# Reordering ScalarE, GpSimd and DVE in the attention steps of a gated cross-attention and mixture-of-experts kernel

## The chip, the cores and the metric

One core of a Trainium2 chip. The metric is the device time of one execution in microseconds (us). Engines: PE or TensorE (matrix products), DVE or VectorE, ACT or ScalarE, POOL or GpSimd, SP or SyncE (issues DMAs).

## What is computed

Two residual blocks over x, 32 sequences of 128 tokens and 128 dimensions. Cut to what matters:

```python
def _L0_xattn_ref(q, k, v, attn_mask, wq, bq, wk, bk, wv, bv, wo, bo):      # 16 heads of 8 dimensions
    scores = einsum('bhqd,bhkd->bhqk', Q, K) * scale + attn_mask + local_window_mask
    out = einsum('bhqk,bhkd->bhqd', softmax(scores), V)
    return out @ wo + bo

def _L0_ffn_ref(x, gate_w, w1, w3, w2):                                      # 8 experts, 2 per token
    probs = softmax(x @ gate_w)
    expert_weights, expert_indices = top_k(probs, 2)
    expert_weights = expert_weights / expert_weights.sum(-1)
    out = sum over experts i of ((silu(x @ w1[i]) * (x @ w3[i])) @ w2[i]) * weight of i

x = x + tanh(g_xattn) * _L0_xattn_ref(layernorm(x), ctx, ctx, mask, ...)
x = x + tanh(g_ffn) * _L0_ffn_ref(layernorm(x), ...)
```

With two experts per token the two weights follow from the odds, the exponential of the difference of the two best logits: 1 / (1 + odds) and odds / (1 + odds).

## The kernel before

It has three stages in one program. The projections come first (to about 68 us of the profile), then 32 attention steps, one for each sequence ("batch"; 68 to 271 us), then 71 expert tiles of 128 rows (to the end at 501 us). Every engine has its own instruction stream, written out by hand; streams meet only at semaphores (`wait_ge`, `then_inc`). The batches are in eight groups of four; `at.b` is the batch, `at.g` its group, `at.j` its place in the group (0 to 3). The steps of batches 0 to 7 are written out, those of 8 to 23 are a loop of two turns over eight steps, those of 24 to 31 are written out again; `at.known` is true in the parts that are written out.

In its step for batch b, TensorE (`step` of `attend_tensor`) computes the scores of b into four banks (`score`), turns the last batch's values (`turn_values`, line 898), computes the first two banks of maximum scores for batch b+3 (`score_max`, lines 845 and 829), turns the maxima of b+2 (`turn_max`, line 862), and then the first half of the values of b (`values`, line 889). The values wait for `exp_done` (ScalarE), `vst_ready` (GpSimd's `copy_v`) and `attn_ready` (DVE's `normalise` of batch b-1). The other banks, the turned output (907), the second half of the values and the projection of b-1 (913) follow.

ScalarE (`step` of `attend_scalar`): the copy of the last values, two exponentials of two banks each (`exps`, line 1019), the copy and the DMA of the maxima, the copy of the last output, the squares for a later norm. DVE (`step` of `attend_vector`): `normalise` the last output (lines 1138, 1140), take the maxima of the four banks of b+3 (line 1112, in three parts), split them (1128, 1134) around the residual of b-1 (1120). GpSimd: `copy_v` for b+1 (line 1275), at its start, behind the values of b-1.

The routing of a finished group r is spread over the four steps of the group behind it (`route(at, phase)` gives the group at `at.j == phase`). DVE chooses the two best experts in phase 1 (`choose`), takes the ranks and scales the logit gap in phase 2 (`take_ranks`, line 1180, `scale_gap`, line 1176, at the end of the step). In phase 3 ScalarE turns the gap into odds (`odds`, line 1051, waits for `gap_ready`) and normalises the second half of the group's rows (`norm_rows(r, 1)`, line 1034); DVE's `places` computes the rows' places and the two gates from the odds (`ed1`, lines 1191 and 1196). GpSimd computes `rstd2` and `shift2` in phase 2 (`route_std`), and one group later takes places and gates (`place_rows`) and scatters the rows to the experts' lists, eight indirect DMAs per group (`scatter`, line 1318), two, three, two and one in the four steps. In phase 3 it also adds the output bias to the rows of the next group (`add_bias`, line 1268); DVE's first residual of that group waits for it (`bias_added`). The last group's routing (`LAST`) runs among the first expert tiles (`late`).

Of the kernel before, what the change touches and what calls it, by code (L numbers as in the profile page):

```python
# [26 lines left out]
ALU = mybir.AluOpType  # L27
ACT = mybir.ActivationFunctionType
AX = mybir.AxisListType
# [8 lines left out]
def build(nc, x, ctx_in, mask_in, g_xattn, g_ffn, wq, bq, wk, bk, wv, bv, wo, bo, gate_w, w1, w3, w2, out):  # L38
# [6 lines left out]
    NG = B // GB  # L45
# [44 lines left out]
    with ExitStack() as stack:  # L90
# [911 lines left out]
        def attend_scalar(act, first_part):  # L1002
# [50 lines left out]
            def step(at):  # L1053
                last, ahead = at.plus(-1), at.plus(AHEAD)
                if at.is_past(1) and last.exists():
                    copy_values(last)
                if (r := route(at, 3)):
                    odds(r)
                    norm_rows(r, 1)
                if at.exists():  # L1060
                    exps(at, 0)
                if at.exists():
                    exps(at, 1)
                if at.plus(2).exists():
                    copy_max(at.plus(2))
                    load_max(at.plus(2))
                if at.is_past(1) and last.exists():
                    copy_attn(last)
                if (r := route(at, 2)):
                    norm_rows(r, 0)  # L1070
                if (r := route(at, 3)):
                    copy_choice(r)
                if at.is_past(2):
                    square(at.plus(-2))
# [31 lines left out]
        def attend_vector(dve, bias_v, split, take_gates):  # L1106
# [77 lines left out]
            def places(r, part):  # L1184


                if part == 0:
                    nc.vector.tensor_tensor(tmp[:], oh[:], rank[:].unsqueeze(1).to_broadcast(kgbe), ALU.mult)
                    nc.vector.tensor_reduce(new_oh[:], ohb[:].rearrange("p b e -> p e b"), AX.X, ALU.add)
                    dve.wait_ge(odds_ready, r.g + 1)  # L1190
                    nc.vector.tensor_scalar(ed1[:], ed[:], 1.0, None, ALU.add).then_inc(place_step, 1)
                elif part == 1:
                    dve.wait_ge(place_step, r.g * 2 + 1)
                    nc.vector.tensor_reduce(posf[:], tmp[:], AX.X, ALU.add)
                    nc.vector.tensor_tensor(oh_sum[:], oh_sum[:], new_oh[:], ALU.add).then_inc(oh_summed, 1)
                    nc.vector.reciprocal(ed1[:], ed1[:]).then_inc(place_step, 1)

            def step(at):
# [11 lines left out]
                for part, banks in enumerate((range(0, 1), range(1, 3), range(3, NB))):  # L1210
# [10 lines left out]
                    if chosen:  # L1221
                        choose(chosen, part)
                    if placed and part < 2:
                        places(placed, part)
# [10 lines left out]
            def late(t):  # L1235

                if 2 <= t <= 4:
                    choose(LAST, t - 2)
                elif t == 6:
                    take_ranks(LAST)  # L1240
                    scale_gap(LAST)
                elif t == 8:
                    for part in range(2):
                        places(LAST, part)
                elif t >= 10:
                    plan_rest(dve, t - 10)
# [17 lines left out]
        def attend_gpsimd(pool, last_part):  # L1264
# [32 lines left out]
            def place_rows(r):  # L1297

                pool.wait_ge(place_step, r.g * 2 + 2)
                stand_alone(pool)  # L1300
# [29 lines left out]
            def step(at):  # L1330
                sent = Group(at, 2)
                if at.plus(1).exists():
                    copy_v(at.plus(1))
                if (r := route(at, 2)):
                    route_std(r)
                    route_tokens(r)
                if at.known and at.b == 2:
                    padding_rows()
                if sent.exists():
                    if at.j == 0:  # L1340
                        place_rows(sent)
                    scatter(sent, (range(0, 2), range(2, 5), range(5, 7), range(7, 8))[at.j])
                if at.j == 3 and (not at.known or at.g + 1 < NG):
                    add_bias(at.g + 1)
                if at.j == 3 and sent.exists() and (not at.known or sent.g + 2 < NG):
# [447 lines left out]
```

## Time and profile before

| | us |
|---|---|
| median of 3 runs | 504.6 (504.04 to 507.6) |
| profiled execution, own time | 502.74 |
| its span in the profile | 501.0 |
| TensorE busy | 417.8 |
| DVE busy | 296.0 |
| GpSimd busy | 255.9 |
| ScalarE busy | 240.7 |

The span is that of one execution, from its first to its last instruction. Times in the rows below are us from the span's start. In a row of the timeline the first number is the start, the second the duration of the instructions that it merges (their count is behind the x), and the brackets give how long the engine had been idle before, and what ended that. Ends of matrix products are modelled.

### The profile page before, as it was taken

Reading aid. Unit: us, or ns where it says so; the run is one execution under the profiler, and the core shown is the slowest. Engines: PE = TensorE matmul, PEld = TensorE weight load, DVE = VectorE, ACT = ScalarE, POOL = GpSimd, SP = SyncE. Lnnn points to the kernel's source line nnn. Section 1 sums busy time; section 2 is a strip of 40 time slices with the busy share of each in tenths; the row PEclk is TensorE's granted clock in tenths of the full one; section 3 lists DMA queues with packets and bytes.
Section 4 is the critical chain, followed back from the end, with each engine's and each line's share of the span. In section 5 each row is a group of like instructions: output and inputs, shape, how many; then the busy total and the mean of one; then the engine's idle time right before and its main releaser. Section 6 shows DMA issues by size and latency. Waiting matters only on the chain.

```text
span 501.0 us, 14418 instructions
## 1 busy us (share of the span) xinstructions
PE 417.8 (83%) x4547; PEld 368.2 (73%) x4548; DVE 296.0 (59%) x786; ACT 240.7 (48%) x564; POOL 255.9 (51%) x312
## 2 busy tenths in 40 slices
PE   2879799987786778787676949999999999999980
PEld 2656578765665566665565948999899999999980
DVE  4876977876676575766852524684445454545430
ACT  3777236664654456464554526443344444444430
POOL 5743603235444454535354266577666655646561
PEclk9999979999898999989897979999999999999996
DMA  8945534554545445579822223333354434333225
GB/s 224 252 104 98 95 67 88 91 98 87 83 80 92 82 78 80 90 114 347 294 59 59 59 40 53 44 51 60 61 77 62 54 52 52 42 48 43 25 28 178
DMA packets 74783, 46.24 MB, mean 92 GB/s; under 512 B 8608, under 2 KB 71490, under 8 KB 74562
## 3 DMA queue, kind: packets, MB, share of 16 engines
q1 hardware_dynamic: 59072, 34.84, 32.2%
q0 software_dynamic: 12272, 8.92, 13.2%
q10 hardware_dynamic: 3392, 1.88, 1.5%
q8 instruction: 25, 0.41, 0.4%
q14 instruction: 22, 0.18, 0.1%
HBM read 18.12 MB, written 14.20 MB: 64 GB/s over the span
## 4 chain that ended last, share of the span: by engine, by line
PE 67%; DVE 9%; ACT 9%; issue 5%; DMA 3%; another core or an unknown queue 3%; ACTq 1%; POOL 1%; POOLq 0%; SPq 0%; DVEq 0%
PE ps_scores L1603 23%; PE ps_max_scores L1611 12%; PE ps_values L889 7%; PE ps_max_scores L845 6%; PE ps_scores L875 4%; PE ps_max_scores L829 4%; DVE rsplit L1112 3%; PE ps_scores L829 2%; DMA sums_scratch<-yt,xg 2%; ACT pT L1019 2%; PE ps_values L898 2%; PE ps_out L913 2%; ACT xn L474 2%; PE ps_out L907 1%
## 5 line engine op out<-in xcount | busy, mean ns | idle before, releaser
L1724 POOL DMA_INDIRECT sums_scratch<-yt,xg x71 | 115.0, 1619 | 78.1 <-DMA sums_scratch<-yt,xg 31.0
L1603 PE MATMUL ps_scores<-xgT,qs 128*128 128x128 f32 x1136 | 142.7, 280 | 9.2 <-ACT xgT L1649 8.7
L1603 PEld LDWEIGHTS ps_scores<-xgT,qs 128*128 128x128 f32 x1136 | 135.8, 196 | 10.7 <-ACT xgT L1649 9.9
L1112 DVE TENSOR_REDUCE rsplit<-ps_max_scores 128x4 f32<-128x512 f32 x128 | 85.2, 686 | 37.0 <-PE ps_max_scores L829 30.3
L1690 DVE TENSOR_TENSOR qs<-qs,ps_scores 128x512 f32<-128x512 f32 x71 | 48.8, 688 | 92.5 <-PE ps_scores L1603 64.9
L1318 POOL DMA_INDIRECT expert_rows_scratch<-xr,pos x64 | 64.8, 1013 | 27.7 <-issue 15.7
L1611 PE MATMUL ps_max_scores<-w_all,qs 128*128 x568 | 75.8, 277 | 1.9 <-ACT yt L1660 1.5
L1019 ACT ACTIVATE pT<-ps_scores 128x1024 f32<-128x1024 f32 x64 | 62.4, 1017 | 24.0 <-PE ps_scores L829 23.9
L1611 PEld LDWEIGHTS ps_max_scores<-w_all,qs 128*128 128x128 f32 x568 | 69.6, 193 | 2.5 <-issue 2.5
L889 PE MATMUL ps_values<-pT,vst 128*32 128x128 f32 x1024 | 44.4, 293 | 28.5 <-ACT pT L1019 18.6
L1653 ACT ACTIVATE qs<-ps_scores 128x512 f32<-128x512 f32 x71 | 42.4, 597 | 33.7 <-PE ps_scores L1603 30.4
L845 PE MATMUL ps_max_scores<-ks,qs 121*128 121x128 bf16 x512 | 51.3, 229 | 7.0 <-DVE rsplit L1112 6.2
L1275 POOL COPY vst<-va 128x144 f32<-128x144 f32 (+1 forms) x32 | 10.2, 318 | 90.6 <-PE ps_values L889 87.5
L1552 DVE COPY qs<-w_all 128x1024 f32 x71 | 50.1, 706 | 9.9 <-issue 3.8
L889 PEld LDWEIGHTS ps_values<-pT,vst 128*32 128x32 f32 x1024 | 25.8, 114 | 40.5 <-issue 24.7
L845 PEld LDWEIGHTS ps_max_scores<-ks,qs 121*128 121x128 bf16 x512 | 35.8, 101 | 22.9 <-DVE rsplit L1112 15.1
L1660 ACT ACTIVATE yt<-ps_max_scores,xg 128x128 f32<-128x128 f32 x71 | 26.1, 368 | 50.8 <-PE ps_max_scores L1611 40.1
L875 PE MATMUL ps_scores<-qs,ks 124*128 124x128 bf16 x512 | 47.0, 224 | 0.0
L875 PEld LDWEIGHTS ps_scores<-qs,ks 124*128 124x128 bf16 x512 | 41.3, 101 | 2.5
L829 PE MATMUL ps_max_scores<-wmask,ident_b 128*128 128x256 bf16 x128 | 36.9, 288 | 0.0
L829 PE MATMUL ps_scores<-wmask,ident_b 128*128 128x256 bf16 x128 | 36.0, 281 | 0.0
L1649 ACT COPY xgT<-ps_values 128x128 f32<-128x128 f32 x69 | 18.4, 266 | 26.4 <-PE ps_values L1595 22.2
(202 smaller groups left out, 535.0 us busy)
## 6 DMA issues: line engine op xcount, KB each, us to landing
qs<-w_all SPq DMA_DIRECT2D x96, 64.0 KB
ks<-w_all SPq DMA_DIRECT2D x96, 64.0 KB
w_all<-in_L_ffn_w_dram SPq DMA_DIRECT2D x24, 256.0 KB
xg<-expert_rows_scratch SPq DMA_DIRECT2D x71, 65.0 KB, 1.8
xs<-in_x_dram SPq DMA_DIRECT2D x4, 512.0 KB, 5.8
sums_scratch<-xs SPq DMA_DIRECT2D x8, 256.0 KB, 3.0
sums_scratch<-yt,xg POOLq DMA_INDIRECT x71
expert_rows_scratch<-fill SPq DMA_DIRECT2D x16, 65.0 KB
```

The lines of the kernel that those rows point to most:

```text
L829: return nc.tensor.matmul(bank.rearrange("p (h s) -> p h s", s=S)[:, :, QUART:3 * QUART], ident_b[:], wmask[:], start=False, stop=True)
L845: nc.tensor.matmul(bank[:, j * S:(j + 1) * S], qs[at.u][0:ROWS_M, h, col:col + S], ks[at.u][0:ROWS_M, h, col:col + S], start=(j == 0), sto ...
L875: nc.tensor.matmul(bank[:, j * S:(j + 1) * S], ks[at.u][0:ROWS_X, h, col:col + S], qs[at.u][0:ROWS_X, h, col:col + S], start=(j == 0), sto ...
L889: ins = nc.tensor.matmul(psm[j * QW:(j + 1) * QW, half * P:(half + 1) * P], vst[:, at.c % 2, i, second * QW:(second + 1) * QW], pT[:, 2 * ...
L1019: nc.scalar.activation(pT[:, lo * HB:hi * HB].rearrange("p h s -> p (h s)"), ps2[:, lo:hi].rearrange("p n s -> p (n s)"), ACT.Exp).then_in ...
L1112: nc.vector.tensor_reduce(rsplit[:, at.c % 2, 0, n * HB:(n + 1) * HB], ps1[:, n % 2].rearrange("p (h s) -> p h s", h=HB), AX.X, ALU.max).t ...
L1318: pool.indirect_dma_start(out=rows_d, out_offset=bass.IndirectOffsetOnAxis(ap=pos[:, r.u, k, j:j + 1], axis=0), in_=xr[:, r.u, k, j], in_o ...
L1552: nc.vector.tensor_copy(w13[:, u % 2].rearrange("p n f -> p (n f)"), w_sb_all[:].rearrange("p e f -> p (e f)")[:, bass.ds(expert(dve, t), ...
L1603: ins = nc.tensor.matmul(bank[u % 2][:, c * P:(c + 1) * P], w13[:, u % 2, n, c * P:(c + 1) * P], xgT[:], start=True, stop=True)
L1611: ins = nc.tensor.matmul(ps_d, hidT[:, u % 2, c * P:(c + 1) * P], w_sb_all[:].rearrange("p e f -> p (e f)")[:, bass.ds(at + 2 * F + c * D, ...
L1690: nc.vector.tensor_tensor(hidT[:, u % 2], act_s[:, u % 2], ps_b[u % 2], ALU.mult).then_inc(hid_ready, 1)
L1724: pool.indirect_dma_start(out=z_d, out_offset=bass.IndirectOffsetOnAxis(ap=xg_u[:, u, X_IDX:X_IDX + 1], axis=0), in_=yt[:, u % YRING], in_ ...
```

## The change

ScalarE takes both exponentials of a step before the odds, and the odds come right behind them; the second `norm_rows` moves behind the copy of the last output. In DVE's `places` the two instructions on the odds move to a third part, behind the step's last take, split and residual, and the semaphore `place_step` counts four instructions in place of two. GpSimd adds the bias of group b+1 in the step of batch b, for batches 0 to 6, behind `copy_v`, and no longer in the last step of each group.

```diff
@@ attend_scalar, step
+                if at.exists():
+                    exps(at, 0)
+                    exps(at, 1)
                 if (r := route(at, 3)):
                     odds(r)
-                    norm_rows(r, 1)
-                if at.exists():
-                    exps(at, 0)
-                if at.exists():
-                    exps(at, 1)
...
                 if (r := route(at, 3)):
+                    norm_rows(r, 1)
                     copy_choice(r)
@@ attend_vector, places
                 if part == 0:
                     nc.vector.tensor_tensor(tmp[:], oh[:], rank[:].unsqueeze(1).to_broadcast(kgbe), ALU.mult)
-                    nc.vector.tensor_reduce(new_oh[:], ohb[:].rearrange("p b e -> p e b"), AX.X, ALU.add)
+                    nc.vector.tensor_reduce(new_oh[:], ohb[:].rearrange("p b e -> p e b"), AX.X, ALU.add)\
+                        .then_inc(place_step, 1)
+                elif part == 1:
+                    dve.wait_ge(place_step, r.g * 4 + 1)
+                    nc.vector.tensor_reduce(posf[:], tmp[:], AX.X, ALU.add).then_inc(place_step, 1)
+                    nc.vector.tensor_tensor(oh_sum[:], oh_sum[:], new_oh[:], ALU.add).then_inc(oh_summed, 1)
+                else:
                     dve.wait_ge(odds_ready, r.g + 1)
                     nc.vector.tensor_scalar(ed1[:], ed[:], 1.0, None, ALU.add).then_inc(place_step, 1)
-                elif part == 1:
-                    dve.wait_ge(place_step, r.g * 2 + 1)
-                    nc.vector.tensor_reduce(posf[:], tmp[:], AX.X, ALU.add)
-                    nc.vector.tensor_tensor(oh_sum[:], oh_sum[:], new_oh[:], ALU.add).then_inc(oh_summed, 1)
+                    dve.wait_ge(place_step, r.g * 4 + 3)
                     nc.vector.reciprocal(ed1[:], ed1[:]).then_inc(place_step, 1)
@@ attend_vector, step
-                    if placed and part < 2:
+                    if placed:
                         places(placed, part)
@@ attend_vector, late
-                    for part in range(2):
+                    for part in range(3):
                         places(LAST, part)
@@ attend_gpsimd, place_rows
-                pool.wait_ge(place_step, r.g * 2 + 2)
+                pool.wait_ge(place_step, r.g * 4 + 4)
@@ attend_gpsimd, step
                 if at.plus(1).exists():
                     copy_v(at.plus(1))
+                if at.known and at.b + 1 < NG:
+                    add_bias(at.b + 1)
...
-                if at.j == 3 and (not at.known or at.g + 1 < NG):
-                    add_bias(at.g + 1)
```

## Rows read from the trace of the kernel before

**Rows 1.** The page, part 1: busy time of each engine, share of the span, instructions.
```profile
PE 417.8 (83%) x4547; PEld 368.2 (73%) x4548; DVE 296.0 (59%) x786; ACT 240.7 (48%) x564; POOL 255.9 (51%) x312
```

**Rows 2.** Waits: who waited for whom, total us, times, longest us.
```profile
POOL vst L1275 <- PE ps_values L889: 87.5, 27, 8.6
...
PE ps_values L889 <- ACT pT L1019: 18.6, 11, 3.3
...
ACT ed L1051 <- DVE ed L1176: 14.5, 7, 2.4
...
POOL sums_scratch L1724 <- DMA sums_scratch<-xs: 8.6, 1, 8.6
```

**Rows 3.** Timeline of the step of batch 11, all engines.
```profile
126.50 0.27 PE L829 MATMUL ps_scores<-wmask,ident_b 128*128 128x256 bf16 x1
...
126.75 0.98 POOL L1318 DMA_INDIRECT expert_rows_scratch<-xr,pos  x1 [0.37 <-issue]
...
127.03 0.17 DVE L1134 TENSOR_TENSOR rsplit<-rsplit 128x16 f32<-128x16 f32 x1
...
127.28 0.38 PE L898 MATMUL ps_values<-ident,oT 128*128 128x128 f32 x2
...
127.43 1.61 DVE L1176 TENSOR_TENSOR ed<-ed,rstd 128x4 f32<-128x4 f32 x1
...
127.75 1.26 POOL L1268 TENSOR_TENSOR xs<-xs,bo_x 128x548 f32 x1
...
128.18 0.27 PE L862 MATMUL ps_out<-ident,rsplit 128*128 128x128 f32 x1
...
128.97 0.24 DVE L1138 RECIPROCAL rden<-ps_values 128x16 f32<-128x16 f32 x1
129.08 0.20 ACT L1051 ACTIVATE ed<-ed 128x4 f32<-128x4 f32 x1 [2.36 <-DVE ed L1176]
...
129.25 0.29 DVE L1140 TENSOR_TENSOR attn<-ps_values,rden 128x128 f32<-128x128 f32 x1
...
129.98 1.91 ACT L1019 ACTIVATE pT<-ps_scores 128x1024 f32<-128x1024 f32 x2
...
131.03 0.65 PE L889 MATMUL ps_values<-pT,vst 128*32 128x128 f32 x16 [2.58 <-ACT pT L1019]
```

**Rows 4.** Timeline of TensorE and DVE at batches 7, 27 and 31.
```profile
104.25 0.64 PE L889 MATMUL ps_values<-pT,vst 128*32 128x128 f32 x16 [1.23 <-ACT pT L1019]
...
237.92 2.00 DVE L1128 TENSOR_TENSOR rsplit<-rsplit 128x16 f32<-128x16 f32 x1
...
242.00 0.29 DVE L1140 TENSOR_TENSOR attn<-ps_values,rden 128x128 f32<-128x128 f32 x1
...
242.63 1.08 PE L889 MATMUL ps_values<-pT,vst 128*32 128x128 f32 x16 [1.85 <-ACT pT L1019]
...
265.56 0.36 DVE L1120 SCALAR_TENSOR_TENSOR xs<-ps_out,tg,xs 128x137 f32<-128x137 f32 x1 [5.14 <-remote]
...
266.42 0.29 DVE L1140 TENSOR_TENSOR attn<-ps_values,rden 128x128 f32<-128x128 f32 x1
...
268.28 0.64 PE L889 MATMUL ps_values<-pT,vst 128*32 128x128 f32 x16 [3.32 <-ACT pT L1019]
```

**Rows 5.** Windows of TensorE: stretch, length, busy (instructions), granted clock, DMA share, GB/s.
```profile
130.00:135.60 5.60, 4.51 (x57) 0.75 0.61 79
...
157.90:163.90 6.00, 4.91 (x60) 0.72 0.60 85
...
187.10:191.60 4.50, 3.37 (x59) 1.00 0.59 75
...
213.90:219.50 5.60, 4.57 (x59) 0.70 0.59 81
...
241.50:247.00 5.50, 4.37 (x58) 0.69 0.87 282
```

**Rows 6.** Timeline of DVE in the step of batch 3, beside an `add_bias`.
```profile
81.56 0.54 DVE L1128 TENSOR_TENSOR rsplit<-rsplit 128x16 f32<-128x16 f32 x1
```

## Prediction

> **What bounds the kernel now.** I read the page first: TensorE is busy for 83% of the span, ScalarE for 48% [rows 1], so work taken off another engine is worth nothing unless TensorE was standing still for it. The next view was that of the waits, longest first. Two of its lines meet the change: ScalarE at the odds, 14.5 us in seven waits for DVE's `scale_gap`, and TensorE at the values, 18.6 us in eleven waits for the exponentials [rows 2]. Seven is the number of groups whose routing runs inside the attention loop (the eighth is handled among the expert tiles), so the question became what stands between the scores and the exponentials in the fourth batch of a group (batches 7, 11, 15, 19, 23, 27, 31; "j3" below).
>
> The timeline of batch 11 answers it [rows 3]. The first two banks of scores are there at 126.77, and ScalarE is free: it waits 2.36 us for `scale_gap`. The exponentials start only at 129.98, since the odds (129.08) and two `norm_rows` stand ahead of them. DVE's `scale_gap` begins at 127.43 and lasts 1.61 us for four columns; it ends at 129.04, just behind GpSimd's `add_bias` (127.75 to 129.01). TensorE is done with its other work at 128.45 and starts the values at 131.03: 2.58 us idle. Batches 15, 19 and 23 repeat this with 2.62, 2.58 and 2.59 us (not shown). The other three, and the DVE instruction that was late in two of them, are in [rows 4]. So two things are in series on the path of a j3 step: an addition of GpSimd that holds DVE, and ScalarE's order.
>
> **The change part by part.** *ScalarE's order.* In a j3 step the exponentials now start when the scores are there, at 126.8 instead of 129.98 in batch 11. The pair takes 1.91 us, so its first half ends at about 127.8 and no longer ends last. *What is late next.* The values also wait for the normalised output of the batch before (`attn`), which stands behind `scale_gap` on DVE and ends at 129.54 [rows 3]. That is where the second edit counts. *The bias.* `add_bias` leaves the j3 steps. Bounds for `scale_gap` are then 1.61 us (it is held all the same) and the 0.17 us that DVE's subtraction of similar width takes at 127.03. It began 0.3 us before the scatter ahead of the addition ended (127.73), so I take 0.3: most of the hold lies under the addition. From 127.73 the transposed values are there too (127.66), the two instructions take 0.57 us as now (128.97 to 129.54), and `attn` is ready at 128.3, ahead of TensorE's own 128.45. The wait goes whole. For the four batches like it: 2.58 + 2.62 + 2.58 + 2.59 = 10.4 us.
>
> Batch 7 [rows 4]: the whole wait of 1.2 us goes; DVE was not held at `scale_gap` there. Batch 27: DVE's subtraction took 2.00 us beside the addition against 0.17 us elsewhere; without it everything behind is 1.83 us earlier, `attn` ends at 242.29 - 1.83 = 240.46, and the values start there instead of at 242.63: 2.1 us. Batch 31: `attn` ends at 266.71 whatever ScalarE does, because DVE's residual came only at 265.56, after a wait of 5.14 us that the trace gives to no engine. The values start at 266.8 instead of 268.28; as one `norm_rows` pair more then stands ahead of ScalarE's copy for the first expert tile, I count 1.1 of these 1.5 us. Together 1.2 + 10.4 + 2.1 + 1.1 = 14.8 us.
>
> *TensorE's clock.* In four of the steps behind a j3 wait the granted clock falls from 2.4 to 1.2 GHz for a while (means of 0.69 to 0.75 over the step), and these steps take 5.60, 6.00, 5.60 and 5.50 us; the one behind batch 19 stays at 1.00 and takes 4.50 us [rows 5]. It is the same work, so 1.1 + 1.5 + 1.1 + 1.0 = 4.7 us are the price of the lower level, and each fall is preceded by idle time that goes. Bounds: 0 (the fall has another cause) and 4.7; I take 4.7, as the rows show no other cause. What batch 31 could add, I leave at nothing.
>
> *What is added.* Seven additions of 1.25 us now run in batches 0 to 6, each behind `copy_v`; batch 3 had one before, so it is the row for the price: DVE's subtraction took 0.54 us beside it against 0.17 us [rows 3, 6]. The addition of batch 0 falls before the loop's first scores. In batches 1, 2, 4 and 5 it would meet the same instruction, and the 0.37 us vanish where DVE waits for the transposed values next. In batch 6 I expect it to meet the subtraction of `choose`, ahead of an output that is only just in time for TensorE: at most 0.7 us. Bounds for the whole edit: 0, and 1.83 us (the longest hold seen) in each of five batches, 9.2; I take 0.7, since the one measured like case is batch 3. The Trainium skill speaks against this edit: its page "GPSIMD Engine Reference" (section "Specifications") says that GpSimd shares its SBUF interfaces with VectorE and contends with DVE instructions that have two SBUF inputs. The held instructions of the trace, `scale_gap` and the subtraction, are of that kind, so it agrees; by it each of the five moved additions holds DVE, and if nothing covered the 0.37 us of batch 3 the edit would cost 1.9 us in place of 0.7.
>
> *What is moved.* `norm_rows(r, 1)` goes from before the exponentials to behind `copy_attn`. With the odds it takes 0.90 us (129.08 to 129.98), which now stands ahead of the next batch's exponentials, so these may be up to 0.9 us late. In batch 11's order the first half is done 0.65 us before TensorE asks for it (127.8 against 128.45), and ScalarE is idle for half of the time, so I cost it at nothing. Without any cover it is 0.9 us in each of seven batches, 6.3 us. The two DVE gates (`ed1` and its reciprocal, four columns as `scale_gap`) go behind the step's last take and residual, with one wait more. Only `place_rows` on GpSimd waits for them; behind it are two scatters and the next `copy_v`. GpSimd waits 87.5 us in 27 times for the values at `copy_v` [rows 2], which hides it; without that, a GpSimd late by the whole step would cost its 4.5 us. Behind batch 31 the gates follow a residual that they led before; GpSimd stands 8.6 us there ahead of its first send [rows 2], which covers a whole step as well.
>
> **Sum.** 14.8 + 4.7 - 0.7 = 18.8 us. The profiled execution's own time is 502.74 us (span 501.0), so 483.9 us; the median of the runs, 504.6, lies 1.86 above it, so I forecast 485.8 us for the median.
>
> **The rivals.** *The clock does not follow* (0.14). It did not fall behind batch 19's wait, which is as long as batch 11's, so its cause need not be this idle time. Then only 14.1 us come: 490.5 us. *DVE stays held* (0.10). If it is the scatter that holds `scale_gap`, `attn` stays at 129.54 and 2.58 becomes 1.5 us in four batches: 4.3 us less, 490.1; with the remaining idle the low clock may stay too, 494.8. Against it: the subtraction at 127.03 took 0.17 us in the middle of the same scatter [rows 3]. *The wait moves to the next step* (0.07): ScalarE is late for batches 8, 12 and so on, 6.3 us: 492.1. *Another wait ends last in the j3 steps* (0.05), such as the banks that DVE must empty, which it did during TensorE's wait before; then little comes of the edit, within 1% of 504.6. *Slower* (0.04): a wait like DVE's 5.14 us ahead of the residual of batch 29 [rows 4], which the trace gives to no engine, appears in each group because the instructions ahead of it have moved. It costs 5.1 us per group; from the fourth group on it outweighs 18.8, and with all seven the time is 485.8 + 36 = 522. Against it: the edit adds a single wait to DVE's stream per group.
>
> **How the numbers follow.** The forecast has the remaining 0.60, with its own range of 481 to 490. Its best case is 479: the clock behind batch 31 gives as much as the dearest of the four (1.5), the additions cost nothing (0.7), and the wait of 5.14 us is gone with the moved instructions, 7.3 us less. The range reaches from there to 495.5, just past DVE held at the low clock. It takes in the first three rivals and leaves out the last two and the tails. Faster by over 1% 0.91, within 1% 0.05, slower 0.04; about 1% is what a measurement of this kernel can tell from no change.
>
> **What would show it.** `scale_gap` at 0.3 us or less in every j3 step; no wait of ScalarE at the odds; the waits of the values for the exponentials down from 18.6 us to a few; granted clock near 1.00 in the steps behind j3; the seven additions ahead of batch 7; the experts' stage as long as before and some 19 us earlier. The forecast is wrong if the values then wait for DVE in the same steps, or if the steps behind j3 take more than 5 us.

## The result, and the profile after

| | before | changed |
|---|---|---|
| median of 10 runs, us | 504.66 (501.76 to 508.55) | 489.47 (486.2 to 491.83) |
| profiled execution, own time | 502.74 | 485.36 |
| its span | 501.0 | 483.7 |

The ratio is 0.9684, with a 95% interval of 0.9643 to 0.9724: 15.2 us by the medians, 17.4 us between the two profiled executions, against 18.8 us in the forecast. In a later set of runs the changed kernel came out at 0.9717 [0.9665, 0.9768] (e5 below).

The page's part 1 of the changed kernel, which answers to [rows 1]: TensorE has the same work in a shorter span, so its share rises from 83 to 86%.

```profile
PE 416.6 (86%) x4547; PEld 364.9 (75%) x4548; DVE 289.2 (60%) x786; ACT 240.0 (50%) x564; POOL 260.1 (54%) x312
```

The waits of the changed kernel, which answer to [rows 2] (total us, times, longest; `vst` is now written by line 1277, `ed` by 1198). "remote" means that the trace names no engine that ended the wait, "issue" that it shows nothing that was waited for.

```profile
POOL vst L1277 <- PE ps_values L889: 46.2, 18, 6.5
...
ACT attnT L1028 <- remote: 20.0, 6, 3.9
...
POOL pos L1303 <- DVE ed L1198: 15.6, 7, 7.5
...
DVE rsplit L1111 <- remote: 13.4, 6, 2.7
PE ps_values L889 <- issue: 11.1, 15, 1.7
...
PE ps_values L889 <- ACT pT L1019: 3.1, 6, 0.6
```

The two waits that the change was read from are gone: none at the odds (14.5 us before), and 3.1 us instead of 18.6 at the values for the exponentials. What is new stands above them: GpSimd waits only half as long for TensorE (46.2 against 87.5 us), and the waits of ScalarE's copy and DVE's take that the trace gives to no engine have grown from 9.1 and 6.4 us to 20.0 and 13.4. GpSimd now also waits for the moved gates (`pos`, 15.6 us in seven waits): six of them, 8.0 us together, lie in the attention steps, where the kernel before had none.

The timeline of the step of batch 11 in the changed kernel, which answers to [rows 3]:

```profile
125.65 1.94 ACT L1019 ACTIVATE pT<-ps_scores 128x1024 f32<-128x1024 f32 x2
...
126.18 0.98 POOL L1320 DMA_INDIRECT expert_rows_scratch<-xr,pos  x1 [0.37 <-issue]
...
126.87 0.16 DVE L1175 TENSOR_TENSOR ed<-ed,rstd 128x4 f32<-128x4 f32 x1
...
127.77 0.64 PE L889 MATMUL ps_values<-pT,vst 128*32 128x128 f32 x16 [0.47 <-ACT pT L1019]
```

`scale_gap` takes 0.16 us where it took 1.61, in the middle of a scatter, and the exponentials start 2.1 us ahead of the values and no longer 1.05. Of TensorE's 2.58 us of idle time 0.47 are left.

Windows of TensorE in the changed kernel, by its steps (stretch, length, busy and instructions, granted clock, DMA share, GB/s). The first five are steps behind a j3 wait and answer to [rows 5]; the last two are a step into the third batch of a group and the step into batch 30.

```profile
127.77:132.69 4.92, 4.84 (x78) 1.00 0.59 102
...
151.78:156.82 5.04, 4.85 (x78) 1.00 0.51 109
...
176.29:181.22 4.93, 4.85 (x78) 1.00 0.58 99
...
200.26:205.05 4.79, 4.79 (x79) 1.00 0.57 101
...
225.56:232.10 6.54, 4.84 (x78) 1.00 1.00 324
...
138.44:145.78 7.34, 5.72 (x79) 1.00 0.64 117
...
238.45:244.68 6.23, 5.17 (x58) 0.73 0.27 69
```

The granted clock is 1.00, that is 2.4 GHz, in all five, where it had fallen in four to means of 0.69 to 0.75. The fifth, behind batch 27, still takes 6.54 us; in its stretch the DMA engines are full, and TensorE has a wait of 1.70 us without a releaser at its end. The low level is not gone for good: the steps into batches 30 and 31 run at means of 0.73 and 0.75, where they ran at 1.00 before.

**Where the time went.** A step's length is the distance from the start of the first half of the values of one batch to that of the next, in TensorE's timeline. Summed over batches 5 to 31 by the place in the group of the batch that the step ends at (into j0 are the six steps behind a j3 wait; the others are seven each), in us:

| kernel | into j3 | into j0 | into j1 | into j2 |
|---|---|---|---|---|
| before | 57.59 | 37.45 | 41.72 | 43.47 |
| e4, TensorE kept busy | 58.51 | 31.75 | 42.26 | 46.86 |
| e1, bias alone | 48.51 | 32.05 | 43.58 | 50.21 |
| e2, ScalarE's order alone | 47.85 | 31.03 | 44.62 | 50.56 |
| e3, both | 41.27 | 30.93 | 44.65 | 51.06 |
| changed (with the gates) | 42.14 | 31.29 | 41.22 | 48.88 |
| e6, first norm later | 43.31 | 35.61 | 49.45 | 51.41 |
| e12, scatters moved | 54.57 | 33.77 | 49.39 | 39.77 |

From before to changed: 15.4 us less in the steps into j3, 6.2 less in those behind them, 0.5 less into j1, 5.4 more into j2: 16.7 us. The experts' stage keeps its length (268.28 to 501.0 before, 251.44 to 483.7 after: 232.7 and 232.3 us).

### The profile page after: what moved, and what is told of

Same layout as the page of the kernel before. It is cut to its first block, busy times and chain, and to the rows that moved or that the text cites. A ratio compares the mean times of both kernels' runs of the same rounds, so it can differ in the third digit from the quotient of the medians.

```text
span 483.7 us, 14422 instructions
## 1 busy us (share of the span) xinstructions
PE 416.6 (86%) x4547; PEld 364.9 (75%) x4548; DVE 289.2 (60%) x786; ACT 240.0 (50%) x564; POOL 260.1 (54%) x312
## 4 chain that ended last, share of the span: by engine, by line
PE 61%; issue 10%; DVE 8%; ACT 7%; DMA 4%; POOL 3%; another core or an unknown queue 2%; ACTq 2%; POOLq 1%; DVEq 0%; SPq 0%
PE ps_scores L1605 21%; PE ps_max_scores L1613 10%; PE ps_values L889 7%; PE ps_max_scores L845 5%; PE ps_scores L875 5%; DMA sums_scratch<-yt,xg 4%; PE ps_max_scores L829 3%; DVE rsplit L1111 2%; PE ps_scores L829 2%; ACT pT L1019 2%; PE ps_out L913 2%; ACT xn L474 1%; POOL sums_scratch L1726 1%; ACT w_all L464 1%
## 5 line engine op out<-in xcount | busy, mean ns | idle before, releaser
L1726 POOL DMA_INDIRECT sums_scratch<-yt,xg x71 | 118.7, 1671 | 71.7 <-DMA sums_scratch<-yt,xg 29.1
L1605 PE MATMUL ps_scores<-xgT,qs 128*128 128x128 f32 x1136 | 141.1, 278 | 9.8 <-ACT xgT L1651 9.2
L1605 PEld LDWEIGHTS ps_scores<-xgT,qs 128*128 128x128 f32 x1136 | 134.1, 194 | 11.3 <-ACT xgT L1651 10.1
L875 PE MATMUL ps_scores<-qs,ks 124*128 124x128 bf16 x512 | 48.3, 224 | 1.2 <-issue 1.1
L1277 POOL COPY vst<-va 128x144 f32<-128x144 f32 (+1 forms) x32 | 10.2, 319 | 63.7 <-PE ps_values L889 46.2
L1028 ACT COPY attnT<-ps_out 128x128 f32<-128x128 f32 x32 | 8.5, 265 | 51.3 <-PE ps_out L907 28.9
```

What stands on the lines that cost most here:

```text
L875: nc.tensor.matmul(bank[:, j * S:(j + 1) * S], ks[at.u][0:ROWS_X, h, col:col + S], qs[at.u][0:ROWS_X, h, col:col + S], start=(j == 0), sto ...
L1605: ins = nc.tensor.matmul(bank[u % 2][:, c * P:(c + 1) * P], w13[:, u % 2, n, c * P:(c + 1) * P], xgT[:], start=True, stop=True)
L1726: pool.indirect_dma_start(out=z_d, out_offset=bass.IndirectOffsetOnAxis(ap=xg_u[:, u, X_IDX:X_IDX + 1], axis=0), in_=yt[:, u % YRING], in_ ...
```

## Experiments

Ratios are to the kernel before, run on the same chip. They are not quotients of the two medians and differ from these by up to 0.5% (e2: 0.9801 against 0.9848), so a difference of that size between two kernels is not told here.

**e1_bias_only**: the bias's additions alone, ScalarE's order as before.

```diff
+                if at.known and at.b + 1 < NG:
+                    add_bias(at.b + 1)
...
-                if at.j == 3 and (not at.known or at.g + 1 < NG):
-                    add_bias(at.g + 1)
```

> The kernel before with the bias edit alone: additions in batches 0 to 6, ScalarE and DVE as before. If GpSimd's addition is what held scale_gap (my theory), scale_gap takes about 0.2 us in batches 11, 15, 19 and 23 in place of 1.61, the odds are ready 1.4 us earlier there and 1.8 us earlier in batch 27, the values still wait for the exponentials (about 1.2 us each), and the kernel gains 4 x 1.4 + 1.8 - 0.7 = 6.7 us, up to 5 us more where the granted clock then stays at 2.4 GHz: 493 to 498 us. If the scatter holds scale_gap (rival), it stays near 1.6 us and the time is that of before, 504 to 505.

Measured: 496.93 us beside 506.59, ratio 0.9772 [0.9711, 0.9832]. `scale_gap` takes 0.16 us in every group. The waits of this kernel:

```profile
PE ps_values L889 <- ACT pT L1019: 9.1, 7, 3.4
...
ACT ed L1051 <- DVE ed L1176: 3.4, 3, 1.9
```

So the addition, and not the scatter beside it, held DVE. Half of TensorE's wait stays, because ScalarE still takes the odds first.

**e2_act_only**: ScalarE's order alone, additions as before.

```diff
+                if at.exists():
+                    exps(at, 0)
+                    exps(at, 1)
                 if (r := route(at, 3)):
                     odds(r)
-                    norm_rows(r, 1)
-                if at.exists():
-                    exps(at, 0)
-                if at.exists():
-                    exps(at, 1)
...
+                    norm_rows(r, 1)
                     copy_choice(r)
```

> The kernel before with ScalarE's order alone; additions in the j3 steps and DVE's gates in the middle, as before. Theory of two things in series: scale_gap keeps 1.6 us, the exponentials start with the scores, and the values then wait for DVE's attn instead, about 1.1 us each in batches 11, 15, 19 and 23. Gain 1.2 (batch 7) + 4 x 1.5 + 0.3 + 1.1 = 8.6 us, and up to 5 us by the clock: 491 to 496 us. If ScalarE's order is all that counts (rival), this kernel is as fast as the changed one, 489.

Measured: 498.89 us beside 506.59, ratio 0.9801 [0.974, 0.9863], 2.9 us above the theory's range and further above the rival's 489. The timeline of batch 11, DVE and GpSimd, says why; the held instruction is now the split:

```profile
127.24 1.84 DVE L1133 TENSOR_TENSOR rsplit<-rsplit 128x16 f32<-128x16 f32 x1
...
127.77 1.27 POOL L1267 TENSOR_TENSOR xs<-xs,bo_x 128x548 f32 x1
```

and its waits show who pays:

```profile
PE ps_values L889 <- DVE attn L1139: 7.1, 7, 1.6
```

Every j3 step from batch 11 on has one DVE instruction of 1.62 to 2.01 us beside the addition, `scale_gap` (154.07) or one of the two splits. With the exponentials out of the way the values wait for the normalised output instead. That is the prediction's reason for counting the two edits together; still, alone they bring 9.7 and 7.7 us by the medians.

**e3_act_and_bias**: both, without the move of DVE's gates (against the changed kernel):

```diff
-                else:
                     dve.wait_ge(odds_ready, r.g + 1)
                     nc.vector.tensor_scalar(ed1[:], ed[:], 1.0, None, ALU.add).then_inc(place_step, 1)
-                    dve.wait_ge(place_step, r.g * 4 + 3)
+                elif part == 1:
+                    dve.wait_ge(place_step, r.g * 2 + 1)
...
-                pool.wait_ge(place_step, r.g * 4 + 4)
+                pool.wait_ge(place_step, r.g * 2 + 2)
```

> ScalarE's order and the bias edit, with DVE's gates left in the middle of the step. If the gates' move is needed (DVE waits for the late odds ahead of the second bank), the step j3 grows by that wait, up to 1 us in each of seven, 490 to 496 us. In the trace of the changed kernel the odds of batch 11 end at 127.7 and DVE comes to the first gate at 128.3, so I expect no wait and no difference: 488 to 491 us.

Measured: 493.58 us beside 506.59, ratio 0.9718 [0.9657, 0.978]. **e5_after_again** is the changed kernel, run once more on a chip where e6 to e8 ran.

> The changed kernel once more, as the one to hold the next three against on the same chip. Every theory: ratio 0.965 to 0.972, that is 488 to 492 us beside 506; the first j3 waits of the values for the exponentials are 0.4 to 0.7 us in batches 11, 15, 19 and 23, TensorE stops 0.8 to 1.6 us in the middle of the values' second half in batches 9, 13, 17 and 21 with no releaser in the trace.

Measured: 491.16 us beside 506.49, ratio 0.9717 [0.9665, 0.9768]. The ratios of e3 and e5 are the same (by the medians they gain 13.0 and 15.3 us): the move of the gates brings or costs nothing that can be told. By the medians the two edits together (13.0 us) are worth less than the 17.4 of e1 and e2 added up; by the table, one execution of each, they are not: 12.3 us against 5.9 and 6.2. There the steps into j3 gain 16.3 of 18.8 us, those behind them 6.5 of 11.8, and the steps into j1 and j2 lose 10.5 instead of 18.6.

Where those steps lose their time differs between the kernels. GpSimd and TensorE at batch 13 in the kernel before:

```profile
143.15 0.96 POOL L1318 DMA_INDIRECT expert_rows_scratch<-xr,pos  x1 [0.30 <-issue]
...
143.52 0.64 PE L889 MATMUL ps_values<-pT,vst 128*32 128x128 f32 x16 [0.87 <-issue]
...
145.19 0.40 PE L845 MATMUL ps_max_scores<-ks,qs 121*128 121x128 bf16 x4 [1.02 <-DVE rsplit L1112]
```

and in e3:

```profile
141.27 0.97 POOL L1317 DMA_INDIRECT expert_rows_scratch<-xr,pos  x1 [0.30 <-issue]
...
141.66 0.64 PE L889 MATMUL ps_values<-pT,vst 128*32 128x128 f32 x16 [0.86 <-issue]
...
144.07 0.40 PE L845 MATMUL ps_max_scores<-ks,qs 121*128 121x128 bf16 x4 [1.76 <-DVE rsplit L1111]
```

In both, the last of the second step's three scatters ends 0.6 us behind the start of the values (144.11 and 142.24), and TensorE then waits for DVE at the third bank of maximum scores. In the changed kernel that wait is gone, but `place_rows`, which stands ahead of the group's first scatter, waits for the moved gates, as here behind batch 11:

```profile
131.77 0.19 POOL L1303 CAST pos<-posf 128x8 uint32<-128x8 f32 x1 [1.22 <-DVE ed L1198]
```

**e4_filler**: the kernel before, with twelve products into free columns while TensorE waits in j3.

```diff
+                if route(at, 3):
+                    pe.wait_ge(attn_ready, at.b)
+                    for _ in range(12):
+                        nc.tensor.matmul(psm[:, 2 * P:4 * P], ident_b[:], wmask[:].rearrange("p h s -> p (h s)"),
+                                         start=True, stop=True)
```

> The kernel before with twelve products more (128 columns of ident_b by 256 of the window mask, into columns of ps_values that nobody reads) in each j3 step, put between DVE's normalised output and the values, where TensorE was idle; nothing else is changed, and the products leave the results alone. They fill some 1.3 of the 2.6 us of idle time. If the idle time is what the clock falls behind (my theory), the steps behind batches 11, 15, 23 and 27 take about 4.5 us at a granted clock near 1.00 and the kernel gains 3 to 5 us: 500 to 502. If the fall has another cause (rival), the steps keep 5.5 to 6.0 us at 0.7 and the time stays at 504 to 505 or grows by the products' own time.

Measured: 503.52 us beside 506.59, ratio 0.9945 [0.9906, 0.9985], 1.5 us above the range expected. Windows of TensorE in four of the steps behind j3:

```profile
131.40:135.90 4.50, 4.44 (x71) 1.00 0.59 74
...
158.80:163.50 4.70, 4.59 (x70) 1.00 0.60 88
...
213.60:218.40 4.80, 4.80 (x76) 1.00 0.53 84
...
241.00:246.50 5.50, 4.60 (x72) 1.00 0.98 305
```

With part of the idle time filled and nothing else changed, the clock stays at 1.00 in the steps where it had fallen [rows 5], and the steps into j0 lose 5.7 us. So the price of the low level was rightly laid to the idle time ahead of it. Idle time is not all that decides: before the change the clock did not fall behind batch 19's 2.58 us, and in e4 it falls in the steps into batches 10 and 23 (means of 0.79 and 0.82), where it had not. Of the 5.7 us, 3.9 come back in the steps into j1 and j2 and 0.9 in j3.

**e6_norm_late**: the changed kernel with the first `norm_rows` out of the third step.

```diff
                 if at.plus(3).exists():
                     load_max(at.plus(3))
+                if (r := route(at, 3)):
+                    norm_rows(r, 0)
...
-                if (r := route(at, 2)):
-                    norm_rows(r, 0)
```

> The changed kernel, with norm_rows(r, 0) taken out of the third step of a group and put into the fourth, behind the maxima's copy and ahead of the output's. Theory (what is left of the j3 wait comes from ScalarE's 0.88 us for norm_rows(r, 0) in the step before, which makes the copy of the values and so the exponentials late): the waits of 0.46 to 0.63 us in batches 11, 15, 19 and 23 go, about 2 us of the changed kernel's time, 486 to 488.5 us. Rival (the wait comes with the scores themselves, or ScalarE is then late one step further on, since both norms stand in one step, 1.76 us): the waits stay or come back in batches 12, 16, 20 and 24, 489 to 492 us.

Measured: 500.85 us beside 506.49, ratio 0.9877 [0.9833, 0.9921]: 9.7 us slower than the changed kernel, far outside both expectations. The waits of this kernel:

```profile
PE ps_out L913 <- ACT attnT L1028: 7.6, 10, 1.6
```

and its timeline in the step of batch 15:

```profile
161.97 0.88 ACT L1034 ACTIVATE xr<-xs,shift,rstd 128x128 f32 x2 [0.99 <-ACT npT L1007]
...
162.76 0.24 ACT L1028 COPY attnT<-ps_out 128x128 f32<-128x128 f32 x1
...
163.05 0.50 PE L913 MATMUL ps_out<-wo_x,attnT 128*128 128x137 f32 x2 [0.31 <-ACT attnT L1028]
```

The norm now stands ahead of the copy of the last output, and TensorE's projection waits for that copy: 4.3 us more in the steps into j0, 0.8 to 1.0 in each of the first five, of which 0.3 to 0.6 are waits for ScalarE's copies that the trace shows. The 0.5 us waits of the values in batches 11, 15, 19 and 23 did go, so their cause was named rightly. 8.2 us more are in the steps into j1. Four waits of 1.43 to 1.57 us, 6.0 of the 7.6 at the projection, lie there (batches 9, 13, 17, 21): ScalarE's copy has no releaser and resumes 1.0 to 1.3 us behind the second of two scatters, a stop of the kind described below. (This profiled execution took 504.09 us, 3.2 above the median, so the row in the table is longer by about as much.)

**e8_odds_norm**: the changed kernel with the second norm straight behind the odds.

```diff
                     odds(r)
+                    norm_rows(r, 1)
...
-                    norm_rows(r, 1)
                     copy_choice(r)
```

> The changed kernel, with norm_rows(r, 1) straight behind the odds, ahead of the copy of the maxima, in place of behind the copy of the last output. Theory (ScalarE has time behind the exponentials, and what sets the next step's exponentials is the scores): nothing changes, 488 to 492 us, the steps behind j3 at 4.8 to 5.1 us and granted clock 1.00. Rival (the exact place of the norm counts, since the maxima are copied later and TensorE, which turns them, comes late): 0.7 us in each of seven groups, 493 to 496 us.

Measured: 494.36 us beside 506.49, ratio 0.9765 [0.9704, 0.9825]; that is the rival's range, but the interval overlaps e5's, so the 3.2 us are not settled. In its profile the steps into j0 cost 1.3 us more, and two steps (into batches 9 and 25) take 9.84 and 9.49 us. The timeline of the first, GpSimd and DVE:

```profile
115.66 0.96 POOL L1320 DMA_INDIRECT expert_rows_scratch<-xr,pos  x1 [0.30 <-issue]
...
117.76 0.26 DVE L1137 RECIPROCAL rden<-ps_values 128x16 f32<-128x16 f32 x1 [3.49 <-remote]
```

DVE stands for 3.49 us with no releaser, and resumes behind GpSimd's third scatter in a row. That is the kind of stop that the next kernels look for.

**e7_pe_shift and e11_pe_shift_small**: the changed kernel with 32, and with 11, products at the start of TensorE's stream.

```diff
+            for _ in range(32):
+                nc.tensor.matmul(psm[:, 0:P], ident_b[:], ident_b[:], start=True, stop=True)
```

> The changed kernel, with 32 products of 128x128 more at the start of TensorE's stream, into a bank that is written again afterwards; everything behind stands 64 instructions later in the stream. Theory (the stops of TensorE that the trace gives to no engine, 11.1 us in 15 from batch 6 to 31, belong to places in TensorE's stream of instructions and not to what the other engines do): the stops in the middle of the values' second half of batches 9, 13, 17 and 21 are found at another instruction, their sum stays between 7 and 15 us, and the time stays within 1.5% of the changed kernel's, 483 to 497 us. Rival (they belong to what the other engines do in that step): they stay in the middle of the values of the same batches, each within 0.3 us of 1.13, 0.83, 1.55 and 0.82, and the time is the changed kernel's plus what the added products cost at the start.

> As the kernel with 32 products ahead of TensorE's stream, with 11 (22 instructions in place of 64). With 64 instructions the stop in the second half of the values stayed behind the 13th or 14th of its 16 products, where it is in the changed kernel. Theory (the stop belongs to an address in TensorE's stream of which 64 instructions are a whole multiple): it is found some 11 products earlier or later in the step. Rival (it belongs to what happens in this step): it stays behind the 13th to the 15th product. Both: the sum of TensorE's waits by itself at the values is 9 to 15 us and the time 486 to 493 us.

Measured: 490.73 us beside 506.49, ratio 0.9718 [0.9658, 0.9778], and 488.33 beside 505.75, 0.966 [0.9599, 0.9721]. The timeline of TensorE in the second half of batch 9's values, with 11 products:

```profile
115.73 1.03 PE L891 MATMUL ps_values<-pT,vst 128*32 128x128 f32 x14
117.24 0.27 PE L891 MATMUL ps_values<-pT,vst 128*32 128x128 f32 x1 [0.48 <-issue]
117.96 0.29 PE L891 MATMUL ps_values<-pT,vst 128*32 128x128 f32 x1 [0.45 <-issue]
```

The stop stays behind the 12th to the 15th of the sixteen products, whatever stands ahead in the stream; the same place of the step, not the same address. The theory of the address falls for both shifts.

**e9_small_loads and e10_small_loads_before**: the changed kernel and the one before, with SP's loads for groups 2 to 7 cut to an eighth.

```diff
-                    sp.dma_start((qs, ks)[side][u][UNIT_AT[n]:UNIT_AT[n] + DK, :, at],
-                                 parts[:, g, PRODUCTS[n][side], at]).then_inc(qk_loaded[u][p], 16)
+                    sp.dma_start((qs, ks)[side][u][UNIT_AT[n]:UNIT_AT[n] + rows, :, at],
+                                 parts[0:rows * H, g, PRODUCTS[n][side], at]).then_inc(qk_loaded[u][p], 16)
...
-                    load_half(sp, g, p)
+                    load_half(sp, g, p, rows=1)
```

> The changed kernel, in which SP's loads of queries and keys for groups 2 to 7 (two sets of twelve DMAs of 64 KB per group, issued in the second and fourth step) move an eighth of the rows each; the number of DMAs and the waits are the same, the values computed from group 2 on are not the reference's. Theory (TensorE's stops that the trace gives to no engine, which brought some 5 us back in the steps into the second and third batch of a group, come while these loads keep the DMA engines busy, mean share 0.61 to 0.66, and go with them): TensorE's waits by itself at the values fall from 11 to 13 us to under 6, the steps into j2 from 7.1 to 7.9 us to under 6.5, the time to 478 to 485 us. Rival (the stops have nothing to do with the loads): the waits stay at 9 to 14 us, the steps into j2 at 7 to 8, and the time at 488 to 492 us.

> The kernel before, with the same cut of the loads. Theory (the loads cost the kernel before less, since its j3 steps left the DMA engines time): it gains at most 3 us, 502 to 505 us beside 506, so that the change would be worth over 20 us without the loads. Rival (the loads do not matter, or cost both kernels the same): 504 to 508, or as much less than 506 as the cut gives the changed kernel.

Measured: 488.47 us beside 505.75, ratio 0.964 [0.9572, 0.9709], and 506.25 beside 505.75, 1.0005 [0.9969, 1.004]. The waits of the first:

```profile
DVE rsplit L1111 <- remote: 18.1, 9, 2.5
...
PE ps_values L889 <- issue: 9.0, 10, 2.1
```

The stops are still there, so they do not come from the bytes of these loads.

**e12_scatter_split**: the changed kernel with GpSimd's eight scatters of a group placed otherwise.

```diff
-                    scatter(sent, (range(0, 2), range(2, 5), range(5, 7), range(7, 8))[at.j])
+                    scatter(sent, (range(0, 3), range(3, 3), range(3, 6), range(6, 8))[at.j])
```

> The changed kernel, with GpSimd's eight scatters of a group issued as three, none, three and two in the four steps, in place of two, three, two and one; the same rows go to the same places. Theory (TensorE's stops without a releaser, and the same stops of ScalarE, DVE and GpSimd that end together with them, belong to the scatters, of which the second step holds most): the stops in the second half of the values of batches 9, 13, 17 and 21 go, the steps into j2 fall from 7.1 to 7.9 us to under 6.3, and those into j1 or j3 grow by at most as much; 482 to 489 us. Rival (the stops belong to the place in the loop or to DVE's choice of experts in that step): the steps into j2 stay at 7 to 8 us, each step with a scatter more grows by up to 1 us, 489 to 494 us.

Measured: 500.88 us beside 507.72, ratio 0.9855 [0.9822, 0.9887]. The time expected by the theory is missed by 12 us, but the stops went where the scatters went. In the changed kernel, the first two steps of the group behind batch 11 (all engines):

```profile
134.75 0.98 POOL L1320 DMA_INDIRECT expert_rows_scratch<-xr,pos  x1 [0.30 <-issue]
...
136.34 0.37 ACT L1024 COPY oT<-ps_values 128x256 f32<-128x256 f32 x1 [1.51 <-remote]
136.41 0.69 DVE L1111 TENSOR_REDUCE rsplit<-ps_max_scores 128x4 f32<-128x512 f32 x1 [1.90 <-PE ps_max_scores L829]
136.56 0.32 POOL L1277 COPY vst<-va 128x144 f32 x1 [0.83 <-remote]
...
139.81 0.97 POOL L1320 DMA_INDIRECT expert_rows_scratch<-xr,pos  x1 [0.30 <-issue]
...
141.16 0.38 PE L889 MATMUL ps_values<-pT,vst 128*32 128x128 f32 x2 [0.83 <-issue]
...
142.00 0.69 DVE L1111 TENSOR_REDUCE rsplit<-ps_max_scores 128x4 f32<-128x512 f32 x1 [2.01 <-remote]
142.04 0.27 ACT L1028 COPY attnT<-ps_out 128x128 f32<-128x128 f32 x1 [3.36 <-remote]
```

The last of two scatters ends at 135.73 and ScalarE, DVE and GpSimd's own copy resume within 0.22 us of each other, 0.6 to 0.8 us behind it; the last of three ends at 140.78, TensorE resumes at 141.16, DVE and ScalarE at 142.0. In e12 the first step has three:

```profile
139.14 0.97 POOL L1320 DMA_INDIRECT expert_rows_scratch<-xr,pos  x1 [0.30 <-issue]
...
140.18 0.37 ACT L1024 COPY oT<-ps_values 128x256 f32<-128x256 f32 x1 [2.24 <-remote]
...
140.96 0.69 DVE L1111 TENSOR_REDUCE rsplit<-ps_max_scores 128x4 f32<-128x512 f32 x1 [3.34 <-remote]
```

ScalarE's and DVE's stops have grown from 1.51 and 1.90 to 2.24 and 3.34 us. The windows of e12's steps into batches 13, 14 and 15:

```profile
135.80:142.99 7.19, 5.53 (x78) 1.00 0.46 91
142.99:148.24 5.25, 4.79 (x79) 1.00 0.56 78
148.24:155.97 7.73, 5.23 (x84) 1.00 0.48 89
```

Without scatters in the second step, the step into j2 takes 5.25 us where it took 7.34 with three. One scatter more, the third, lengthens the step into j1 from 5.75 to 7.19 us and that into j3 from 6.00 to 7.73, all with the clock at 1.00. So a third scatter in a step costs more than one scatter's 0.97 us of GpSimd, and two steps with three lose more than the one without gains: 8.2 and 12.4 us against 9.1 in the table. (The table's sums of e12 hold some steps at a lower clock, such as those into batches 9, 11, 18 and 19 at means of 0.61 to 0.85, and the 9.26 us of batch 31; the three windows above do not.) Two scatters in each step, which this suggests, was not run.

## Why the prediction came out as it did

- **ScalarE's order and DVE's hold.** Both steps held. The odds wait is gone, and `scale_gap` is at the low bound (0.16 us) and not at the 0.3 taken: the hold came from the addition alone (e1), and e2 shows it on whichever DVE instruction stands there, from up to 0.7 us ahead of the addition's recorded start. The rival by which the scatter holds DVE falls.
- **The j3 steps: 14.8 us forecast, 15.4 measured.** Batches 7, 27 and 31 gave 1.3, 2.2 and 1.0 us (1.2, 2.1 and 1.1 forecast), the four others 11.0 (10.4). But the whole wait did not go, as the prediction had it: 0.46 to 0.63 us are left in batches 11, 15, 19 and 23, since ScalarE comes late out of the third step, where another `norm_rows` stands (0.88 us; e6 takes it away, and the waits with it). What makes up for it was not foreseen: TensorE's waits ahead of the rank products, at the front of the same steps, went from 3.8 to 0.5 us. Batch 31's 1.0 us agrees in part by luck, as its step now runs at a mean clock of 0.75.
- **The clock: 4.7 us forecast, 6.2 measured.** Behind batches 11, 15, 23 and 27 the steps are 1.8, 1.9, 1.3 and 1.0 us shorter, where 1.1, 1.5, 1.1 and 1.0 were forecast; the steps at full clock take 4.8 to 5.0 us, measured between the same products, and the low ones 6.1 to 6.9 and 7.5, so the windows of [rows 5] left a part of each slow stretch out. One sign named for a wrong forecast, a step behind j3 of more than 5 us, is met behind batch 27 (6.54 us, at full clock) and, by less than 0.1 us, behind batches 7 and 15. e4 shows the idle time as the cause of these falls, and the rival by which the clock does not follow falls.
- **The additions: 0.7 us forecast, 0.6 measured**, at the place named: in batch 6 the values wait 0.57 us for DVE, and the step into it takes 5.63 in place of 5.02 us. In batches 1 to 5 DVE's split takes 0.54 to 0.56 us beside the addition, as [rows 6] said, and the steps keep their length. The Trainium skill's page "GPSIMD Engine Reference" (section "Specifications") has GpSimd contend with DVE's instructions of two SBUF inputs; the trace agrees with that in all five, and the 1.9 us that it would cost without cover did not come.
- **The moved norm and the gates: no time forecast, none measured** (of the steps behind j3 all but the one behind batch 27 take 4.79 to 5.07 us, and e3 and e5 have one ratio). But the reasons given were not good ones; that for the gates is taken up in the next point. For the norm they were that ScalarE is idle for half of the time, and that its exponentials are 0.65 us early in batch 11, where the values in fact wait 0.47 us for them. e6 puts 0.88 us of the same work a few places further forward and loses 9.7 us, 4.3 of them in the steps behind j3. What made it free is that it stands behind the copy for which TensorE's projection waits.
- **What failed: the sum had no term for GpSimd's scatters, and it took the moved gates to be hidden.** The prediction took GpSimd's 87.5 us of waiting at `copy_v` as cover for what it is given, and stopped there. 46.2 us of it are left, and the steps into j2 are 5.4 us longer. The third scatter of the second step used to end 0.6 us behind the start of the values (144.11 against 143.52); now it ends 2.3 us behind (140.78 against 138.44), and the stop falls into the middle of the step. The moved gates put it there: `place_rows` waits for them for 1.15 to 1.64 us in each of six groups. In e1, e2, e3 and e4, whose gates stand where they stood, that scatter ends 0.5 to 0.6 us behind the start of the values of batches 9, 13, 17 and 21, as before, although their steps behind j3 are as short or nearly; in e5 and e7 it ends 2.3 us behind. (In e6, with moved gates and longer steps into j1, it is 0.6.)

  But the gates' place is not what costs the time, since e1 to e4 have longer steps into j2 as well (46.9 to 51.1 us). There DVE, stopped without a releaser, resumes 1.0 to 1.2 us behind the third scatter in 15 of these 16 steps, where before it was 0.3 to 0.4 in three of four; TensorE's wait for it at the third bank grows with that from 1.0 to 1.7 us. The clock has a part in it too: in e1, e2 and e3 it falls in three or four of the steps into j2 (means of 0.64 to 0.80), in the kernel before in one (0.79), in the changed kernel in none ahead of batch 30 (in e5, its second trace, in one). That the stop goes with the scatters is shown by e12; why DVE resumes later is not shown. Of the changed kernel's 5.4 us, 0.6 are those of the additions, and 1.5 belong to the step into batch 30, which now runs at a mean clock of 0.73; the wait for DVE ahead of it, 1.45 us, was 1.48 before, with no fall, so the cause of this fall stays open.

The forecast of 485.8 us lies 3.7 us below the median; the median, 489.47, is only just inside the forecast's own range of 481 to 490. By the steps it is 21.6 us of gain where 19.5 were forecast, less 0.6 for the additions as foreseen, and less 4.3 net in the other steps into j1 and j2, for which the sum had no term: two misses of opposite sign, so that the total is nearer than the account, in part by luck. The rival that came nearest, a wait that moves to the next step, named ScalarE for it; it was GpSimd's scatters, two steps on.

## What to carry to other kernels

For two delays in series on one path, list what ends last behind each, and cost the edits together: here each alone gave back 9.1 and 9.7 us in the steps into j3, and both 16.3. Before calling an instruction free because its engine is idle half of the time, look at what is queued behind it on that engine and who waits for that. When the leading engine gets faster, ask which bursts of the other engines keep their length, which of them the edit itself makes later (here the moved gates and the scatters behind them), and where in the step they will now fall. An engine's long wait may hide that it is late from one reader, and yet the rest of its work moves.

## What the runs showed of the hardware that was not expected

- While GpSimd issues indirect scatters of 128 rows back to back (0.97 us each), the other engines stop or hear late that their inputs are ready, and resume 0.1 to 1.3 us behind the last one; at the same place of the step, DVE's stop is longer with three (3.34 us in e12) than with two (1.90 us in the changed kernel). Whether TensorE's products themselves or the signals of their ends come late can't be read from the trace, since those ends are modelled; which resource they share with the scatters stays open. It is neither the bytes of SP's loads (e9) nor an address in TensorE's stream (e7, e11). The Trainium skill's page "Runtime: NRT & Kernel Launch" (section "Instruction fetch mechanics") says that each engine's sequencer fetches its instructions through a DMA queue of its own while it runs; no run here shows whether it is these fetches that come late.
- The wait of 5.14 us that [rows 4] left without an engine may be of the same kind: in the trace of before the last of three scatters there ends at 264.94, and DVE resumes at 265.56. In e12 DVE has 5.25 us at the same residual and resumes 0.7 us behind the end of the third scatter there (260.73, 261.45); but two more follow it, the first of them from 261.03 on, so the end of the row is not what DVE resumed for. This one was not tested by itself.
- An addition of GpSimd over 548 columns holds a DVE instruction of 4 or 16 columns until its own end: in the kernel before, in e2 and in the changed kernel the held instruction ends 0.02 to 0.04 us behind the addition. So the price hangs on when it starts: 1.6 to 2.0 us in place of 0.17 when it starts 0.3 to 0.7 us ahead of the addition, 0.54 to 0.56 when it starts 0.7 us behind the addition's start (the 0.54 of [rows 6] is such a case). A scatter beside the same instruction does not hold it (0.16 to 0.17 us).
